# A graph network's group table: two of its numbers packed into one word, a third worked out from them

## The edit

The table gets a sixth number per group, `xb * 64 + nwin`. A new helper reads it with one `value_load` and splits it in registers into `nwin` (the low 6 bits) and `xb`. `base` isn't read any more: each group has one block and its extra windows, so `base = xb + k` with k the number of the group, a register addition. Reads per group go from 5 to 2 on VectorE, TensorE and ScalarE in the softmax layers and from 2 to 1 in the GCN layers; on SyncE from 8 to 6 in the softmax layers (with the one of `ahead`) and from 4 to 3 in the GCN layers. The rest of the diff makes room in SBUF: tensors that only the first three layers use are given free ahead of the fourth. `base` of the last entry, behind each loop, is still read from its column.

```diff
@@ -43,6 +43,7 @@
 LN_EPS = 1e-5
 BIG = 1.0e30
 IOA = bass.IndirectOffsetOnAxis
+TW = 6
 TABLE_BITS = (1 << 14) - 1
 TABLE_FITS = "the table is worked out from the group's own destinations"
 WINDOW_FITS = "a group's windows end less than P nodes after the next group's first node"
@@ -69,6 +70,13 @@
         return ins
 
 
+def load_pack(nc, m, eng, g):
+
+    both = eng.value_load(m.ctw[0:1, bass.ds(g * TW + TW - 1, 1)]) & TABLE_BITS
+    bounded = lambda v, lo, hi: nc.s_assert_within(v, lo, hi, skip_runtime_bounds_check_because=TABLE_FITS)
+    return bounded(both & 63, 1, NT), bounded(both >> 6, 0, NT)
+
+
 def semaphores(nc, c, tag):
 
     sems = []
@@ -97,7 +105,7 @@
 def load_wide(nc, m, eng, g, keys):
 
     lim = {"d0": (0, 0, N - 1), "nwin": (1, 1, NT), "base": (2, 0, NGW + NT), "last": (3, 0, N - 1), "xb": (4, 0, NT)}
-    return [nc.s_assert_within(eng.value_load(m.ctw[0:1, bass.ds(g * 5 + k, 1)]) & TABLE_BITS, lo, hi,
+    return [nc.s_assert_within(eng.value_load(m.ctw[0:1, bass.ds(g * TW + k, 1)]) & TABLE_BITS, lo, hi,
                                skip_runtime_bounds_check_because=TABLE_FITS)
             for k, lo, hi in (lim[n] for n in keys)]
 
@@ -135,7 +143,8 @@
         mks = sb("mks", [NGW, 3, P + 1])
         d0w, spw, rew = (sb(n, [1, NGW + 1], I32) for n in ("d0w", "spw", "rew"))
         d0wf, rewf = sb("d0wf", [1, NGW + 1]), sb("rewf", [1, NGW + 1])
-        nww, inw, exw, zero = (sb(n, [1, NGW]) for n in ("nww", "inw", "exw", "zero"))
+        inw, exw, zero = (sb(n, [1, NGW]) for n in ("inw", "exw", "zero"))
+        nww = sb("nww", [1, NGW + 1])
         baw, xbw = sb("baw", [1, NGW + 1]), sb("xbw", [1, NGW + 1])
         gw, zrow = sb("gw", [P, 2, D]), sb("zrow", [P, 2, AGW])
         gwT, att, wqT, wkb, bqc = (sb("gwT", [P, 2, D]), sb("att", [P, 2, 2 * H]), sb("wqT", [P, 2, D]),
@@ -264,21 +273,22 @@
             nc.vector.tensor_copy(rewf[:], rew[:]).then_inc(s_d0, 1)
             y.chain(nc.vector.tensor_scalar(spw[0:1, 0:NGW], spw[0:1, 0:NGW], 7, None, ALU.arith_shift_right))
             y.chain(nc.vector.tensor_copy(exw[:], spw[0:1, 0:NGW]))
-            y.chain(nc.vector.tensor_scalar(nww[:], exw[:], 1.0, None, ALU.add))
-            y.chain(nc.vector.tensor_tensor_scan(inw[:], nww[:], zero[0:1, 0:NGW], 0.0, ALU.add, ALU.add))
+            y.chain(nc.vector.memset(nww[:], 1.0))
+            y.chain(nc.vector.tensor_scalar(nww[0:1, 0:NGW], exw[:], 1.0, None, ALU.add))
+            y.chain(nc.vector.tensor_tensor_scan(inw[:], nww[0:1, 0:NGW], zero[0:1, 0:NGW], 0.0, ALU.add, ALU.add))
             y.chain(nc.vector.memset(baw[0:1, 0:1], 0.0))
             y.chain(nc.vector.tensor_copy(baw[0:1, 1:NGW + 1], inw[:]))
             y.chain(nc.vector.tensor_tensor_scan(inw[:], exw[:], zero[0:1, 0:NGW], 0.0, ALU.add, ALU.add))
             y.chain(nc.vector.memset(xbw[0:1, 0:1], 0.0))
             y.chain(nc.vector.tensor_copy(xbw[0:1, 1:NGW + 1], inw[:]))
-            cw = m.ctw[0:1, :].rearrange("a (g k) -> a g k", k=5)
+            cw = m.ctw[0:1, :].rearrange("a (g k) -> a g k", k=TW)
             y.chain(nc.vector.tensor_copy(cw[:, :, 0], d0w[:]))
-            y.chain(nc.vector.memset(cw[:, :, 1], 1))
-            y.chain(nc.vector.tensor_copy(cw[:, 0:NGW, 1], nww[:]))
+            y.chain(nc.vector.tensor_copy(cw[:, :, 1], nww[:]))
             y.chain(nc.vector.tensor_copy(cw[:, :, 2], baw[:]))
             y.chain(nc.vector.memset(cw[:, :, 3], 0))
             y.chain(nc.vector.tensor_tensor(cw[:, 1:NGW + 1, 3], d0w[0:1, 1:NGW + 1], rew[0:1, 1:NGW + 1], ALU.subtract))
             y.chain(nc.vector.tensor_copy(cw[:, :, 4], xbw[:]))
+            y.chain(nc.vector.scalar_tensor_tensor(cw[:, :, 5], xbw[:], 64.0, nww[:], ALU.mult, ALU.add))
             nc.vector.tensor_scalar(m.steps[:], m.iota[:, 0:NT], float(P), None, ALU.mult)
             nc.vector.memset(m.rcolW[:, NGW:NGW + 1], 0.0)
             y.chain(nc.vector.tensor_scalar(m.first[:], m.iota[:, 0:NT], 0.0, None, ALU.is_equal))
@@ -579,7 +589,9 @@
             sp.sem_inc(s_st, ST)
             load(0, 0)
             with sp.Fori(0, NGW) as k:
-                d0, nwin, base, last = load_wide(nc, m, sp, k, ("d0", "nwin", "base", "last"))
+                d0, last = load_wide(nc, m, sp, k, ("d0", "last"))
+                nwin, past = load_pack(nc, m, sp, k)
+                base = past + k
                 turn(base, d0, last)
                 with sp.If(nwin > 1):
                     with sp.Fori(1, nwin) as i:
@@ -642,7 +654,8 @@
                     nc.vector.reciprocal(rd[:], sd[:]).then_inc(s_rd, 1)
 
             with dve.Fori(0, NGW) as k:
-                nwin, base = load_wide(nc, m, dve, k, ("nwin", "base"))
+                nwin, past = load_pack(nc, m, dve, k)
+                base = past + k
                 with dve.Fori(0, nwin) as i:
                     w = base + i
                     y.at(w * KN)
@@ -698,7 +711,8 @@
             pe.sem_inc(s_ohu, UW)
             with pe.Fori(0, NGW // NBW) as t:
                 for b in range(NBW):
-                    nwin, base = load_wide(nc, m, pe, t * NBW + b, ("nwin", "base"))
+                    nwin, past = load_pack(nc, m, pe, t * NBW + b)
+                    base = past + (t * NBW + b)
                     with pe.Fori(0, nwin) as i:
                         w = base + i
                         for j in range(steps):
@@ -746,7 +760,8 @@
             act.wait_ge(s_zero, 1)
             act.sem_inc(s_ev, 1)
             with act.Fori(0, NGW) as k:
-                nwin, base = load_wide(nc, m, act, k, ("nwin", "base"))
+                nwin, past = load_pack(nc, m, act, k)
+                base = past + k
                 with act.Fori(0, nwin) as i:
                     w = base + i
                     node(w)
@@ -890,7 +905,8 @@
                         hold(m, sp)
                     ahead(k + 1, (b + 1) % 2)
                 if logits:
-                    d0, nwin, xb = load_wide(nc, m, sp, k, ("d0", "nwin", "xb"))
+                    d0, = load_wide(nc, m, sp, k, ("d0",))
+                    nwin, xb = load_pack(nc, m, sp, k)
                     with sp.If(nwin > 1):
                         with sp.Fori(1, nwin) as i:
                             e1 = xb + i
@@ -901,7 +917,9 @@
                             hold(m, sp)
                             window(winx[:], window_start(nc, d0, i), s_xwin)
                 if agg:
-                    d0, nwin, base, last = load_wide(nc, m, sp, k - 1, ("d0", "nwin", "base", "last"))
+                    d0, last = load_wide(nc, m, sp, k - 1, ("d0", "last"))
+                    nwin, xb = load_pack(nc, m, sp, k - 1)
+                    base = xb + (k - 1)
                     turn(base, d0, last)
                     with sp.If(nwin > 1):
                         with sp.Fori(1, nwin) as i:
@@ -1048,7 +1066,8 @@
 
             def body(k, kq, kh, b, logits=True, agg=True, lead=True):
                 if agg:
-                    nwin1, base1, xb1 = load_wide(nc, m, dve, k - 1, ("nwin", "base", "xb"))
+                    nwin1, xb1 = load_pack(nc, m, dve, k - 1)
+                    base1 = xb1 + (k - 1)
                     dve.wait_ge(s_pf, k)
                     dve.wait_ge(s_agx, xb1 + 1)
                     hold(m, dve)
@@ -1058,7 +1077,7 @@
                     else:
                         node_sums(base1)
                 if logits:
-                    nwin, xb = load_wide(nc, m, dve, k, ("nwin", "xb"))
+                    nwin, xb = load_pack(nc, m, dve, k)
                     yk.at(k * KK + 1)
                     dve.wait_ge(s_g[b], kq * GL + GL)
                     if gat:
@@ -1268,9 +1287,10 @@
                     nc.tensor.transpose(psR[0:HH, P:2 * P], W[:, :, UW - 1], m.ident[:]).then_inc(s_rt, 1)
 
                 if agg:
-                    nwin1, base1, xb1 = load_wide(nc, m, pe, k - 1, ("nwin", "base", "xb"))
+                    nwin1, xb1 = load_pack(nc, m, pe, k - 1)
+                    base1 = xb1 + (k - 1)
                 if logits:
-                    nwin, xb = load_wide(nc, m, pe, k, ("nwin", "xb"))
+                    nwin, xb = load_pack(nc, m, pe, k)
                 if agg:
                     pe.wait_ge(s_exp, k)
                     if gat:
@@ -1374,9 +1394,10 @@
 
             def body(k, kq, kh, b, logits=True, agg=True, lead=True):
                 if agg:
-                    nwin1, base1, xb1 = load_wide(nc, m, act, k - 1, ("nwin", "base", "xb"))
+                    nwin1, xb1 = load_pack(nc, m, act, k - 1)
+                    base1 = xb1 + (k - 1)
                 if logits:
-                    nwin, xb = load_wide(nc, m, act, k, ("nwin", "xb"))
+                    nwin, xb = load_pack(nc, m, act, k)
                 if agg:
                     node_exp(base1)
                     if not gat:
@@ -1439,15 +1460,12 @@
         m.ROWS = ("g6", "c6", "b6", "g7", "c7", "b7", "bp", "gat_bias", "prelu1", "prelu2")
```

(26 more changed lines are left out.)

## The program it belongs to

```python
def _gcn_conv(x, edge_index, edge_weight, W, b):      # twice
    deg = segment_sum(ew, col); dis = rsqrt(deg)
    norm = dis[row] * ew * dis[col]
    return segment_sum((x @ W.T)[row] * norm[:, None], col) + b
...
def _segment_softmax(logits, seg, n):
    m = segment_max(logits, seg); e = exp(logits - m[seg])
    return e / (segment_sum(e, seg)[seg] + 1e-16)
...
# third layer (GAT)
logits = leaky_relu(a_src[src] + a_dst[dst], negative_slope=0.2)
x1 = prelu(segment_sum(h[src] * softmax(logits), dst) + gat_bias)
# fourth layer (transformer)
logits2 = einsum('ec,ec->e', q[d2], k[s2]) / sqrt(256)
out = prelu(segment_sum(v[s2] * softmax(logits2), d2) + x1 @ Wskip + bskip)
```

## Where the time went without the edit

| | us |
|---|---|
| median of 3 runs | 5534.28 |
| lowest, highest | 5526.35, 5538.5 |
| profiled execution, own time | 5529.34 |
| its span in the profile | 5527.6 |

### One profiled run, no edit

The page is one execution under the profiler, slowest core; times in us unless marked ns, Lnnn a source line. Parts: engine busy times, 40 slices in busy tenths (PEclk is TensorE's granted clock), DMA queues, the critical chain, the costliest instruction groups (busy, mean ns, idle before and its releaser), DMA issues. The chain is left out here.

```text
span 5527.6 us, 79914 instructions
## 1 busy us (share of the span) xinstructions
PE 4018.7 (73%) x16038; PEld 2990.1 (54%) x16039; DVE 2697.7 (49%) x9963; ACT 867.2 (16%) x2343; POOL 3235.2 (59%) x3401
## 2 busy tenths in 40 slices
PE   2566666666677777768878878886777787778778
PEld 1344444444444444447766667664555565556556
DVE  8444444433333333336666666664444444444444
ACT  4100000001111111111111111111222222222222
POOL 2577777767777766637655655652644444444441
PEclk6687787777777777767777877777888888888888
DMA  4544444444444444324433333331322332332231
GB/s 145 148 130 128 128 130 130 131 116 133 132 135 133 132 121 124 118 66 124 111 100 97 103 101 96 102 90 55 103 81 83 85 84 81 84 85 82 82 86 43
DMA packets 323582, 585.74 MB, mean 106 GB/s; under 512 B 82891, under 2 KB 216070, under 8 KB 322950
## 3 DMA queue, kind: packets, MB, share of 16 engines
q0 software_dynamic: 159744, 440.25, 29.5%
q1 hardware_dynamic: 144153, 125.73, 7.4%
q10 hardware_dynamic: 19056, 12.87, 0.8%
HBM read 514.81 MB, written 63.78 MB: 105 GB/s over the span
## 5 line engine op out<-in xcount | busy, mean ns | idle before, releaser
L844 POOL DMA_INDIRECT g_G<-t,srcI x1664 | 1595.7, 959 | 1299.5 <-ACTq L1407 579.0
L548 POOL DMA_INDIRECT g_G<-t,srcI x1664 | 1598.7, 961 | 550.8 <-issue 501.8
L715 PE MATMUL g_ps<-g_G,g_oh 128*128 128x256 f32 x3328 | 980.9, 452 | 265.8 <-DMA g_G<-t,srcI 230.2
L715 PEld LDWEIGHTS g_ps<-g_G,g_oh 128*128 128x128 f32 x3328 | 749.4, 231 | 504.2 <-issue 268.5
L1224 PE MATMUL g_psA<-g_win,g_ohT 128*128 128x257 f32 x1664 | 611.5, 461 | 108.9 <-DVE g_L L948 108.8
L600 DVE TENSOR_SCALAR g_oh<-iota,g_relx,g_wx 128x128 f32<-128x128 f32 x1664 | 465.0, 363 | 308.8 <-PE g_ps L715 294.7
L948 DVE CUSTOM_DVE_ANT_0 g_junk<-g_G,g_psA 128x257 f32<-128x257 f32 x832 | 351.5, 423 | 427.6 <-PE g_psA L1224 397.0
L1239 PE MATMUL g_ps<-g_G,g_ohp 128*128 128x257 f32 x1664 | 539.9, 414 | 1.0 <-ACT g_ohp L1372 1.0
L1239 PE MATMUL g_ps<-g_Gp,g_oh 128*128 128x264 f32 x1664 | 521.5, 474 | 0.0
L1224 PEld LDWEIGHTS g_psA<-g_win,g_ohT 128*128 128x128 f32 x1664 | 349.8, 225 | 236.9 <-DVE g_L L948 168.7
L934 DVE TENSOR_SCALAR g_oh<-iota,g_relx 128x128 f32<-128x128 f32 x1664 | 425.5, 299 | 72.7 <-DVE g_run L1115 35.4
(11 more groups left out here) (256 smaller groups left out, 3727.2 us busy)
## 6 DMA issues: line engine op xcount, KB each, us to landing
g_G<-t,srcI POOLq DMA_INDIRECT x3328, 2.8
g_own<-t SPq DMA_DIRECT2D x159, 128.0 KB, 2.2
t<-g_t SPq DMA_DIRECT2D x53, 132.0 KB
g_rec<-t SPq DMA_DIRECT2D x53, 132.0 KB
g_rec<-h SPq DMA_DIRECT2D x53, 128.5 KB, 2.7
x<-g_o SPq DMA_DIRECT2D x53, 128.5 KB
g_rec<-x SPq DMA_DIRECT2D x53, 128.5 KB, 2.4
t<-g_t4r SPq DMA_DIRECT2D x53, 128.5 KB, 2.5
```

Source lines behind the costliest of these rows:

```text
L548: pool.indirect_dma_start(G[:, b, u, :], None, table, IOA(ap=m.srcI[:, g * UW + u:g * UW + u + 1], axis=0)).then_inc(s_g[b][u // QW], 16)
L715: last = nc.tensor.matmul(ps[:, 0:D], oh[:, u, :], G[:, b, u, :], start=(u == 0), stop=(u == UW - 1))
L844: pool.indirect_dma_start(G[:, b, u, :], None, table, IOA(ap=m.srcI[:, g * UW + u:g * UW + u + 1], axis=0)).then_inc(s_g[b], 16)
```

## Measured

Faster: a run takes 3.6% less time than it did.

The kernel after takes 5335.51 us (median of 4 runs, 5333.13 to 5338.13), against 5532.88 us before in the same comparison: ratio 0.9644, 95% interval 0.9627 to 0.966. That is 197 us less, more than three times the 56 us that were forecast. The profiled execution's span is 5336.3 us.

The account below looks back on a forecast made before the run. Gathers were taken to bound the GCN layers, mainly VectorE's sequence and reads the softmax layers; 36 (VectorE, third) + 14 (VectorE, fourth) + 6 (TensorE, loop turns) = 56 us saved, giving 5,478 us, range 5,445 to 5,515 us.

Parts of the forecast that it names:

- TensorE's term: Loop turns of the softmax layers: three fewer reads save about 0.8 us each, some 10 us in the fourth, 6 counted.
- VectorE in the third layer: Waits before scale column and mask copy hold VectorE's reads; most of 48 us should show, 36 us taken.
- the share of three quarters: Third layer, VectorE: 36 us taken of 48, since TensorE holds the chain in some groups and unpacking takes a little.
- VectorE in the fourth layer: The chain holds VectorE's table reads for 27.6 us, 0.5% of the span; about half goes, 14 us.
- The GCN layers: Two GCN layers: bound by GpSimd's 1,664 gathers, near 1.25 us each; fewer reads on other engines give nothing.
- The strongest way to the other side: Some 24 loop turns: 7 us stops grow 2 to 3 us, reads saved lay in other waits; 5,590 us, slower 0.04.

Follow-up runs that it names:

- VectorE's reads packed alone: Kernel before with the new table and memory layout, only VectorE reading the one combined word in the two softmax layers, other engines' reads as before: 5490.33 us, ratio 0.9915.
- TensorE packed alone: Kernel before with the new table and memory layout, only TensorE reading the one combined word in the two softmax layers, other engines' reads as before: 5498.61 us, ratio 0.993.
- both together: Kernel before with the new table and memory layout, TensorE and VectorE reading the combined word in the softmax layers, all else as before: 5402.36 us, ratio 0.9759.

## Looking back

### Why the prediction was right in direction and far too small

**Main cause.** TensorE's queue read five numbers of the table in one piece ahead of the first matmul of every group of the two softmax layers (the third, GAT, and the fourth, transformer), and the array ran dry behind it, with no matmul queued: 1.3 to 1.7 us in an ordinary group of the fourth layer, which are gone with two reads. With the reads of TensorE alone put back into the softmax layers of the kernel after, it took 5457.06 us in place of 5335.51: 121.5 of the 197 us, 100 of them in the fourth layer. With all five reads left in the kernel before but spread behind matmuls, the fourth layer took 1569.3 us in place of 1665.5, nearly the 1555.7 of the change. So what cost there was the wait of the group's own matmuls for reads done in one piece, and not the number of reads. In the third layer TensorE's reads are the smaller part: with them as before and all else changed it took 1349.1 us, 54 of its 72 us gained; VectorE's reads alone give 37.

The parts add up if TensorE and VectorE are taken as one. By the ratios their packed reads in the softmax layers together give 133 us, ScalarE's and SyncE's 13 us, TensorE's in the GCN layers 40 us (through the third layer, as told below), and the other engines' in the GCN layers 10 us by the stage times: 196 of the 197 us, closer than the parts are known (the first three to about 9 us each).

**The step that failed: TensorE's term.** The prediction gave TensorE's reads 6 us, because it looked for them only at the turns of the loop (it counted 13, the loop makes 12), where the stop is long (7 us in the third layer, 5.4 us in the fourth). They stood in the path of every group. Even at the turns they were worth more: 1.2 us at each of 11 stops of the fourth layer, 13 us, and 1.9 us at each in the third, for which it had nothing. The same list of waits from which the turns were taken showed it for the weight loads (PEld) of the group's first matmul, which sums the last column (line 1279; kernel before, third layer, 2600 to 3640 us), and the list of the fourth layer (4000 to 5300 us) for the matmul itself; total us, times, longest:

```profile
PEld g_psR L1279 <- issue: 133.0, 40, 8.2
```

```profile
PE g_psR L1279 <- issue: 96.2, 40, 5.6
```

40 times, once in each group of the stretch, and not 10 times. A sum could have been made: five reads started within 1.9 us, that is 0.48 us from one to the next and not the 0.35 us (0.302 and 0.05) that the prediction used. Three fewer are 1.4 us per group, and over 2 x 52 groups about 149 us, an estimate of the most that the shorter reads themselves could give, without what the clock adds. Measured, the stop ahead of that matmul shrank from 1.3 to 1.7 us to nothing in the fourth layer and from 1.7 to 0.5 us in the third.

**VectorE in the third layer: 36 us forecast, 36.8 us with VectorE's reads packed alone.** This term was right, and so was its mechanism: VectorE's waits ahead of the scale column and the mask copy fell by 21 and 17 us over the stretch of 40 groups from which it was read. That the sizes agree to 1 us is luck, as the kernel's time is known to about 9 us and the share of three quarters was a guess. But the layer gained 72 us. VectorE and TensorE wait for each other there, and gains don't add: TensorE packed alone made this layer 57 us longer, VectorE alone 37 us shorter. For the whole kernel TensorE alone gave 34 us, VectorE alone 42 us, and both together 138 us.

**VectorE in the fourth layer: 14 us forecast, 3.0 us measured alone.** The chain of waits gave 27.6 us to VectorE's reads over the whole kernel, and the prediction put it all into this layer. But VectorE waits there for TensorE's sum in all 52 groups, 278.7 us in total before and 285.0 us with its own reads packed, so what it saves it waits longer. With TensorE's reads packed first, VectorE's gave 13 us (1576.1 to 1563.5): 14 us was near, but on the condition that TensorE's stop goes.

**The GCN layers: nothing forecast.** All before the third layer became 10 us shorter (2459.5 to 2449.9 us), 0.4%. GpSimd's gathers keep their pace (961 and 957 ns each). The 10 us are real, though small: all four kernels with new reads of VectorE, ScalarE and SyncE in these layers took 2449.8 to 2452.7 us up to the third layer, with or without TensorE's, and the six with old ones 2457.5 to 2463.5 us. (0.96 and 0.33 us per gather make a pace of 1.29 and not of the 1.25 us that it gave; nothing rests on that.)

**ScalarE and SyncE: no term.** With their reads in the softmax layers put back the kernel takes 13 to 17.5 us more.

**The strongest way to the other side** was that the stops at the turns of the loops grow with other code. They shrank, from 7.2 to 5.3 us in the third layer and from 5.4 to 4.2 us in the fourth; with the reads spread, and so none ahead of the matmul, 3.9 and 3.5 us were left. Yet the worry had a real object: with one edit in the GCN layers, where TensorE's reads aren't in the path, and the third layer's source untouched, a second stop of 1.6 to 2.1 us came up at 11 of its loop turns, and the kernel took 40 us more (5375.46 us). So an edit out of the path took back about a fifth of the gain; the likely reason is that it shifts TensorE's code by 16 instructions. The Trainium skill, "Runtime: NRT & Kernel Launch", section "Instruction fetch mechanics", says that a taken branch to code outside the engine's current window has to wait for that code to be fetched. Stops of 5 us behind the loop branches agree with that. The second stop comes a little behind the branch, between the two passes of one matmul; no trace here shows a fetch, so the mechanism is argued, and only the effect of the edit is shown.

**No term for the clock.** TensorE did the same matmuls in 51 us less busy time in the third layer and 21 us less in the fourth, as the granted clock rose from 0.77 to 0.81 and from 0.83 to 0.87. The engine has two levels here, 1.2 and 2.4 GHz (0.5 and 1 in the records). In the group of the fourth layer from 4602 us before, read in stretches of 1 us, the clock fell at about 4603.7 us, behind a wait of 1.98 us for VectorE and ahead of the stop for the reads, and was back at 4613.9 us; in the group from 4412 us afterwards, with the same kind of wait (1.82 us), it fell at 4414.7 us and was back at 4421.5 us. So the stop for the reads doesn't begin the stretch at the lower level there, but the stretch is 7 us long without it and 10 us with it. The layer's clock goes with it too: 0.83 in all three kernels in which TensorE reads five numbers in one piece, 0.86 to 0.88 in the six in which it reads two or has the five spread. In the third layer it doesn't go with TensorE's reads alone: 0.76 with only these packed, 0.77 with only VectorE's, 0.80 with both.

With transposes that nobody needs put between the reads, five reads kept, the clock rose to 0.80 and 0.90. That kernel was 0.35% slower: in the fourth layer the other matmuls took 79 us less, the transposes 107 us, and the layer became 13.5 us shorter. By TensorE's own account the greater part of the gain of the third layer (51 of 72 us) is in faster matmuls, in the fourth (21 of 110) it isn't; no kernel here changed the clock alone. The Trainium skill, "TensorE: Matmul & The Clock Gate", section "Loop structure matters more than you think", says that the loop nest decides whether matmuls stay at the high clock. The traces before and after agree as far as they go: the same matmuls with other reads in the loop bodies had 0.77 and 0.81, and 0.83 and 0.87.

### What to carry to other kernels

Where a list of waits has "issue" ahead of the first matmul of a loop body, look at how many times it occurs, on PEld too, before calling it a cost of the loop turn. In the fourth layer the small stops of every group were as much in total as the large ones at the turns (58 and 59 us), and the change took away 56 us of the small ones and 13 us of the large ones. Price register reads by their distance on the queue (0.48 us here), not by their own duration. Either make them fewer or spread them behind queued matmuls: spreading alone gave 89 us here (5540.48 to 5451.45 us) with no change of the table. Take two engines that wait for each other together, as one alone can gain little or lose in a layer. And before crediting a change of 1% in a kernel with hardware loops, shift the code by an edit that is out of the path, and see what that does.

### What the runs showed of the hardware

- A read of SBUF into a register takes 0.30 us on TensorE's and VectorE's queue, and five in one piece start 0.48 us apart on TensorE's.
- Each turn of a loop whose body holds four groups stops TensorE for 4 to 5 us with two reads ahead of the first matmul, and for 3.5 to 3.9 us with none.
- One edit with 16 more TensorE instructions ahead of the third layer went with a second stop of 1.6 to 2.1 us between the two passes of one matmul at 11 turns, and made that layer 36 us longer.
- Five reads in one piece go with a lower granted clock in the fourth layer: 0.83, and 0.86 to 0.88 with two reads or with five that are spread; with transposes between the five it was 0.90.
- In the group looked at, the clock fell to its lower level behind a wait of 1.98 us for VectorE and stayed there for 10 us with the stop for the reads, in the other kernel behind 1.82 us and for 7 us without it.
